# An AdaLN block with RWKV attention and an FFN: the r product in split form, k and v read from PSUM, the residual added by an accumulating DMA, another stage order

### What does this kernel compute?

```python
# x: (8, 1024, 512); the six modulation rows come from c (8, 512) and wmod
h = layernorm(x) * (1 + ca) + sa
xx = pad(h)[:, :-1]                                # h shifted by one token
xk = h * mix_k + xx * (1 - mix_k)                  # likewise xv, xr
k, v, sr = xk @ Wk.T, xv @ Wv.T, sigmoid(xr @ Wr.T)
w = -exp(time_decay)
for t in range(T):                                 # per channel; a = b = 0, p = -1e38 first
    q = max(p, u + k[t])
    y[t] = (exp(p - q) * a + exp(u + k[t] - q) * v[t]) / (exp(p - q) * b + exp(u + k[t] - q))
    q = max(p + w, k[t])
    a = exp(p + w - q) * a + exp(k[t] - q) * v[t]
    b = exp(p + w - q) * b + exp(k[t] - q)
    p = q
x = x + ga * ((sr * y) @ Wo.T)
h = layernorm(x) * (1 + cb) + sb
x = x + gb * ffn(h)        # two products, 512 -> 4096 -> 512, with gelu; only the first 2048 tokens get one
```

### What does the change do?

The r product is split as k and v are (`SPLIT` 2 to 3), each of the three mixes has its own buffer, and the rests are written over the mix that they come from. The copies of k and v are gone: the scan, the subtraction and the two multiplications by v read PSUM, and TensorE waits for those readers before it writes k or v again. The gate is no longer multiplied into Wo but into the output product as it leaves PSUM. For the residual SyncE copies x to the output in DRAM, and GpSimd's queue adds the gated product to it with an accumulating DMA. The weights of the output and the numerator have two buffers. The transposes of a step and its k product for the second pair move ahead by one stage on TensorE, and the order on ScalarE and VectorE is new. Cut to its core:

```diff
-SPLIT = 2
+SPLIT = 3
+        whole = sb("whole", [P, SPLIT, CT, ST])
+        mix_lo = nc.alloc_sbuf_tensor_at("mix_lo", [P, SPLIT, CT, ST], F32R, offset=whole_at)
+        mix = [whole[:, 0], whole[:, 1], whole[:, 2]]
...
 # SyncE
-            def residual(step, wait_stored):
-                if wait_stored:
-                    sp.wait_ge(out_stored, step * 16)
-                sp.dma_start(xres[:], x_rows[...]).then_inc(xres_loaded, 16)
-                sp.wait_ge(res_ready, step * 4 + 4)
-                sp.dma_start(out_rows[...], xres[:]).then_inc(out_stored, 16)
+            def residual(step, half, second):
+                if second:
+                    sp.wait_ge(out_stored[1], step * 16)
+                sp.dma_start(out_tokens[bass.ds(step, 1)], x_tokens[bass.ds(step, 1)]).then_inc(x_copied[half], 16)
 # GpSimd
+            def add_to_out(step):
+                pool.wait_ge(x_copied[step % 2], step // 2 * 16 + 16)
+                for t in range(0, TT_, 2):
+                    pool.wait_ge(res_ready, step * 4 + t + 2)
+                    pool.dma_start(out_rows[step, :, t:t + 2], xres[:, t:t + 2], accum_op=ALU.add
+                                   ).then_inc(out_stored[t // 2], 16)
 # ScalarE, one step
                     if ahead:
-                        modulate(s + 1, nb, range(0, 2), False)
+                        modulate(s + 1, nb, range(CT), False)
+                        mixprods(s + 1, 0, range(CT), True)
                     evacuate_r(u, behind)
                     if ahead:
-                        mixprods(s + 1, 0, range(0, 2), True)
-                    log_den(u)
-                    evacuate_kv(u + 1, 1, 0, True)
...
+                        mix_leading(s + 1, 0)
+                    log_den(u, 0)
+                    inverse(u, 0)
                     state_weights(u + 1, 1)
...
+                        mixprods(s + 1, 2, range(CT), True)
                         state_weights(u + 2, 0)
-                        evacuate_kv(u + 2, 0, 1, True)
-                        output_weight(u + 2, 0, True)
+                        mix_leading(s + 1, 2)
+                        output_weight(u + 2, 0, 0, True)
 # TensorE
-                        pe.wait_ge((k_ready, v_ready, r_taken)[m], u)
+                        pe.wait_ge((kp_ready, n2_ready, r_taken)[m], u)
+                        if m == MV:
+                            pe.wait_ge(e2v_ready, u)
...
                     project(s, h, 1, u + 1, range(1, 3), True)
                     if behind:
                         out_project(s - 1, b - 1 + h, 1 - h, range(0, 2), ahead)
...
                     if behind:
                         out_project(s - 1, b - 1 + h, 1 - h, range(2, 4), ahead)
                     if ahead:
-                        project(s + 1, 1 - h, 0, u + 2, range(1, 3), True)
+                        project(s + 1, 1 - h, 0, u + 2, range(1, 2), True)
+                    if not last:
+                        transposes(s + 2, h, range(0, 2), behind)
+                    if ahead:
+                        project(s + 1, 1 - h, 1, u + 3, range(0, 1), True)
+                    if not last:
+                        transposes(s + 2, h, range(2, 4), True)
+                    if ahead:
+                        project(s + 1, 1 - h, 0, u + 2, range(2, 3), True)
 # VectorE
             def weighted_values(u, q):
-                dve.wait_ge(v_ready, u + 1)
+                dve.wait_ge(in_psum[1], u + 1)
                 dve.wait_ge(den_state, u * 2 + 2)
-                nc.vector.tensor_tensor(ha[:], ha[:], vb[:, q], ALU.mult).then_inc(e2v_ready, 1)
+                nc.vector.tensor_tensor(ha[:], ha[:], proj[1][:], ALU.mult).then_inc(e2v_ready, 1)
+                dve.wait_ge(gw_ready, u + 1)
+                nc.vector.tensor_tensor(num[:, q], gw[:, q], proj[1][:], ALU.mult).then_inc(n2_ready, 1)
-            def gate_projection(b):
-                for c in range(CT):
-                    nc.vector.tensor_tensor(wo_ga[:, c], per["wT"][:, MO - SPLIT, c], gate[:], ALU.mult
-                                            ).then_inc(wo_ready, 1)
-                    nc.vector.tensor_tensor(xres[:, t], misc[:, t % 2], xres[:, t], ALU.add).then_inc(res_ready, 1)
+                    nc.vector.tensor_tensor(xres[:, t], misc[:, t % 2], gate[:], ALU.mult).then_inc(res_ready, 1)
...
+                    full_denominator(u + 1, 1)
                     if ahead:
                         state_start(u + 2, 0, 1 - h)
+                        mix_rest(s + 1, 1, (0, 2))
                         running_max(u + 2, 0)
                     if behind:
+                        residual(s - 1, b - 1 + h, range(2, 4), not first)
...
+                    if ahead:
+                        add_shifted(s + 1, 2, range(CT))
+                    numerator(u + 1, 1, 1)
+                    output(u + 1, 1, 1, h, s, not first)
+                    if ahead:
+                        mix_rest(s + 1, 2, (0, 2))
```

More of the change, by code:

```diff
@@ L74, in attention @@
         mix_hi = sb("mix_hi", [P, SPLIT, CT, ST], F32R)
-        mix_lo = sb("mix_lo", [P, SPLIT, CT, ST], F32R)
-        whole = sb("whole", [P, 2, CT, ST])
-        mix = [whole[:, 0], whole[:, 1], whole[:, 1]]
+        whole_at = nc.sbuf_base
+        whole = sb("whole", [P, SPLIT, CT, ST])
+        mix_lo = nc.alloc_sbuf_tensor_at("mix_lo", [P, SPLIT, CT, ST], F32R, offset=whole_at)
+        mix = [whole[:, 0], whole[:, 1], whole[:, 2]]
         state = sb("state", [P, 2, 3, 2, ST + 1])
[L79 to L84, removed]
+        kp_er = sb("kp_er", [P, 2, 2, ST])
+        kp, er = kp_er[:, 0], kp_er[:, 1]
+        num = sb("num", [P, 2, 2, ST])
+        gw = sb("out_weight", [P, 2, 2, ST])
         state_bufs = sb("state_bufs", [P, 2, 2, ST])
         e1, ha = state_bufs[:, 0], state_bufs[:, 1]
-        gw = sb("out_weight", [P, 2, ST])
         yT = sb("yT", [P, 2, CT, ST])
@@ L94, in attention @@
         chan_rows = state_bufs[0:5 * CT, 0, 0, 0:P]
-        w_raw = [t[:].rearrange("p a b c -> p (a b) c") for t in (k_bufs, vb, r_bufs)] + [wo_ga[:]]
-        wmod1 = whole[:].rearrange("p m c t -> p (m c t)").rearrange("p (k n) -> p k n", k=CT)
+        w_raw = [t[:].rearrange("p a b c -> p (a b) c") for t in (gw, num, kp_er)] + [yT[:, 0]]
+        wmod1 = whole[:, 0:2].rearrange("p m c t -> p (m c t)").rearrange("p (k n) -> p k n", k=CT)
         wmod_ga = yT[:, 1]
@@ L99, in attention @@
         mod_rows = ha[0:B, 0:2, :]
-        gate_rows, gate_abs = wo_ga[0:B, 0:2, :], wo_ga[0:B, 2:4, :]
+        gate_rows, gate_abs = xres[0:B, 0:2, :], xres[0:B, 2:4, :]
         pair1 = state[:, 1].rearrange("p a i t -> p (a i t)")
@@ L148, in attention @@
         x_loaded = [sem("x_loaded0"), sem("x_loaded1")]
-        xres_loaded = sem("xres_loaded")
+        x_copied = [sem("x_copied0"), sem("x_copied1")]
         gate_loaded = sem("gate_loaded")
-        out_stored = sem("out_stored")
+        out_stored = [sem("out_stored0"), sem("out_stored1")]
         mod_ready = sem("mod_ready")
@@ L195, in attention @@
         out_rows = out.rearrange("(s t p) c -> s p t c", t=TT_, p=P)
+        x_tokens = io["x"].rearrange("(s t) c -> s t c", t=ST)
+        out_tokens = out.rearrange("(s t) c -> s t c", t=ST)
         block = ctx.enter_context(nc.Block())
@@ L251, in batch @@
                         load_gate(b)
-                    if not first and h == 0:
-                        sp.wait_ge(wo_ready, b * 4)
+                    if not first and h == 1:
+                        sp.wait_ge(res_ready, b * 8)
                         load_gate(b)
@@ L265, in batch @@
                     if not (first and h == 0):
-                        residual(s - 1, not first)
+                        residual(s - 1, 1 - h, not first)
             batch(0, True, 2)
@@ L272, in _ @@
             batch(B - 1, False, 0)
[L274 to L280, removed]
+            residual(STEPS - 1, 1, True)
         @block.gpsimd
@@ L292, in _ @@
                                pattern=[[-1, P]], channel_multiplier=1).then_inc(ident_ready, 1)
+            def add_to_out(step):
[4 more added lines that the diff above has]
+                                   ).then_inc(out_stored[t // 2], 16)
+            for s in range(STEPS - 1):
+                add_to_out(s)
+            step = STEPS - 1
+            pool.wait_ge(x_copied[1], B * 16)
+            for t in range(TT_):
+                pool.wait_ge(res_ready, step * 4 + t + 1)
+                pool.dma_start(out_rows[step, :, t], xres[:, t], accum_op=ALU.add).then_inc(out_stored[t // 2], 16)
+            for half in range(2):
+                pool.wait_ge(out_stored[half], (step + 2) * 16)
         @block.scalar
@@ L332, in mixprods @@
             def mixprods(s, m, cs, old):
[L334 to L342, removed]
+                if old:
+                    act.wait_ge(in_psum[m], s * 2)
                 for c in cs:
@@ L356, in mix_leading @@
```

(170 more changed lines are left out.)

30 lines of the change are left out of this document (4 added, 26 removed).

### What does the profiler show before the change?

How to read it: one execution, slowest core, us unless ns; L and a number is a source line. 1 busy time by engine, 2 the same in 40 slices (tenths; PEclk the granted TensorE clock), 3 DMA queues, 4 the chain that set the end, 5 groups by cost and what they waited for, 6 DMA issues and landing times. The chain is left out here.

```text
span 1644.0 us, 17248 instructions
## 1 busy us (share of the span) xinstructions
PE 1580.9 (96%) x6085; PEld 1113.7 (68%) x6085; DVE 1076.0 (65%) x1409; ACT 917.8 (56%) x1251; POOL 8.3 (1%) x14
## 2 busy tenths in 40 slices
PE   5989999999999999999999599999999999999997
PEld 3655666566665666565663488888888888888886
DVE  4899999999999999999894643232323332333336
ACT  4787887878878888888862562232323232222221
POOL 0000000000000000000000000000000000000000
PEclk9999999999999999999999799999999999999999
DMA  7001221112211122111311401010000000000212
GB/s 282 26 8 52 84 77 56 53 51 83 77 33 58 69 83 77 32 51 51 109 52 71 159 26 52 1 50 2 26 26 26 27 26 26 26 26 3 87 51 102
DMA packets 48277, 93.62 MB, mean 57 GB/s; under 512 B 3892, under 2 KB 3912, under 8 KB 48224
## 3 DMA queue, kind: packets, MB, share of 16 engines
q1 hardware_dynamic: 48224, 92.88, 16.3%
HBM read 71.87 MB, written 21.00 MB: 56 GB/s over the span
## 5 line engine op out<-in xcount | busy, mean ns | idle before, releaser
L1083 ACT ACTIVATE h_raw<-up 128x512 f32<-128x512 f32 x128 | 76.5, 597 | 470.0 <-PE up L1175 469.3
L1244 DVE TENSOR_TENSOR h_lo<-h_raw,h_hi 128x512 fp32r<-128x512 f32 x128 | 88.4, 692 | 242.3 <-ACT h_hi L1088 242.3
L528 PE MATMUL proj<-whole,wT 128*128 128x512 f32 x512 | 225.0, 593 | 2.0 <-DVE whole L707 2.0
L1254 DVE TENSOR_TENSOR y<-down,y 128x512 f32<-128x512 f32 x128 | 88.3, 691 | 211.7 <-PE down L1193 211.7
L546 PE MATMUL misc<-wo_ga,yT 128*128 128x512 f32 x512 | 225.1, 593 | 1.4 <-DVE wo_ga L794 1.4
L523 PE MATMUL proj<-mix_hi,wT_hi 128*128 128x512 f32 x512 | 215.5, 421 | 6.8 <-DVE mix_lo L714 6.8
L1173 PE MATMUL up<-xT_hi,w_hi 128*128 128x512 f32 x512 | 201.0, 393 | 5.1 <-issue 3.8
L524 PE MATMUL proj<-mix_lo,wT_hi 128*128 128x512 f32 x512 | 203.1, 397 | 0.0
L525 PE MATMUL proj<-mix_hi,wT_lo 128*128 128x512 f32 x512 | 203.1, 397 | 0.0
L1191 PE MATMUL down<-w_hi,h_hi 128*128 128x512 f32 x512 | 199.5, 390 | 0.9 <-ACT h_raw L1115 0.9
L1175 PE MATMUL up<-xT_hi,w_lo 128*128 128x512 f32 x512 | 200.1, 391 | 0.0
(11 more groups left out here) (123 smaller groups left out, 2207.9 us busy)
## 6 DMA issues: line engine op xcount, KB each, us to landing
xin<-in_x SPq DMA_DIRECT2D x16, 1024.0 KB, 5.4
xres<-in_x SPq DMA_DIRECT2D x16, 1024.0 KB, 7.4
ffn_wraw<-in_w SPq DMA_DIRECT2D x16, 1024.0 KB, 5.4
out<-xres SPq DMA_DIRECT2D x15, 1024.0 KB, 4.7
x<-out SPq DMA_DIRECT2D x4, 1024.0 KB, 7.3
out<-y SPq DMA_DIRECT2D x16, 256.0 KB, 2.0
y<-out SPq DMA_DIRECT2D x3, 1024.0 KB, 12.0
whole<-in_wmod SPq DMA_DIRECT2D x1, 2048.0 KB, 14.5
```

The costliest lines, as they stand in the source:

```text
L528: last = nc.tensor.matmul(proj[m][:, i], per["wT"][:, m - SPLIT, c, d * P:(d + 1) * P], mix[m][:, c], start=(c == 0), stop=(c == CT - 1))
```

### What were the times without the change?

| | before |
|---|---|
| device time, median of three (range) | 1645.86 us (1644.88 to 1646.19) |
| the profiled execution: its time, its span | 1645.78 us, 1644.0 us |
| TensorE matmul (PE) busy | 1580.9 us, 96% |
| VectorE (DVE) busy | 1076.0 us, 65% |
| ScalarE (ACT) busy | 917.8 us, 56% |
| mean DMA traffic over the span | 57 GB/s |

### What was predicted before the run?

The prediction took the limit to pass from TensorE to VectorE: at best 16 us gained over 16 steps, about half lost in waits, 8 us left, less 1 us at the ends, about 7 us: 1639 us, between 1624 and 1656.

### Faster or slower?

The edit hardly moved the run time (-0.26%).

The changed kernel takes 1641.69 us, the median of 10 runs, against 1646.13 us before: 4.4 us less, a ratio of 0.9974 with a 95% interval of 0.9964 to 0.9984. The execution that was profiled took 1644.51 us, so its span of 1642.7 us lies some 3 us above the typical one.

The account below looks back on a forecast made before the run.

Parts of the forecast that it names:

- TensorE's own saving: Attention step on TensorE: two split r blocks of 5.7 us instead of 7.03 save 2.6 us, leaving about 49.0 us.
- VectorE's work: Attention step on VectorE: 49.4 us plus 2.4 for two subtractions, less 1.25 for gating Wo, gives 50.6 us.
- The waits that remain: Attention steps: waits between the engines and for PSUM banks lose about half of the 16 us gain, 8 us left.
- the 1 us margin: Attention step: it can fall from 51.6 to 50.6 us at best, 16 us over 16 steps.
- The danger that I named: Attention steps: PSUM banks wait for VectorE, its 2.2 us waits stay, step 52.8 us, about 1666 us; slower had 0.25.
- The step before: Attention step of the old kernel: 51.6 us, from r product blocks starting at 496.87 and 548.48 us.
- 8 us left over 16 steps: Attention steps: of at most 16 us gained over 16 steps, about half remains after waits.
- The start and the end: Extra splitting of Wr ahead of the first step and accumulating stores behind the last: perhaps 1 us together.

### Why the sum came out close though two of its terms were missed

The main cause of the measured outcome: the change takes work from TensorE, which was the limit of the attention part, and gives some to VectorE, which was nearly full, and VectorE becomes the limit before most of TensorE's gain is used. A step went from 52.06 to 51.16 us. With a third of the r products left out, 3.7 us a step less for TensorE, the step stayed at 51.16 us and the time at 1641.9 us, where the changed kernel has 1641.7; with the layer-norm statistics taken over 8 columns, 2 us a step less for VectorE, the step fell by 1.98 us and the time to 1612.4 us. In the changed kernel VectorE is busy 118.85 us of 120.

- **TensorE's own saving** was forecast at 2.6 us a step, to 49.0 us. With VectorE relieved TensorE ran without idle time at 49.18 us a step, and with r back in fp32 at 51.62 us, so the saving is 2.4 us. The 49.0 us came out; the saving was 0.2 us too large, as a length that overlaps the next product was set against a distance from start to start.
- **VectorE's work** was forecast at 50.6 us a step, with two subtractions more, the gating of Wo gone, and reads of PSUM at no cost. Busy 118.85 of 120 us in a step of 51.16 is 50.7 us. The subtraction that reads k takes 1225 ns from PSUM and 1225 ns from SBUF. The total is right, though two small misses cancel in it: 114.95 of 120 us in the true step before, 52.06 us, is 49.9 us and not 49.4, so VectorE gained 0.8 us a step and not 1.15.
- **The waits that remain** were put at about half of the 1 us margin, 0.5 us a step. VectorE idles 1.15 of 120 us, 0.5 us a step. Right. The danger that I named, banks held in PSUM and waits as long as before (2.2 us a step), did not come: TensorE waits 5.8 us for VectorE and 7.9 us for ScalarE between 300 and 780 us, but that is the slack of the engine that is no longer the limit, as with VectorE relieved TensorE was busy for all of these 480 us.
- **The step before** was read as 51.6 us from two r products, one step apart. Steps alternate there between 51.4 and 52.8 us; over twelve steps the mean is 52.06 us. So the forecast "8 us left over 16 steps" was too small: 15 steps, from the first scan of the denominators in the first step to that in the last, brought 13.8 us. This term of the sum was mis-sized.
- **The start and the end** were put at "perhaps 1 us together". They cost 12.5 us in the two profiled executions: 5.6 us ahead of the first step, 3.7 us in the last step, 3.2 us between the last residual and the FFN (1.5 us of the first is a modulation product that was slow in that one execution). This is the step of the prediction that failed. Shown by run: with r back in fp32 the running maximum starts at 54.94 us and, where r is split, at 59.8 and 60.2 us in two other runs, so the split of the third weight and of the first r mix costs about 5 us once; with the last residual alone added on VectorE and stored plainly, the time fell by 2.1 us to 1639.6 us. The loss in the last step is read from the trace and was not tried: in one output product TensorE waits 3.2 us for VectorE's residual and then takes 2.9 us more for the 16 records behind the wait, with the granted clock down to 0.50, less 2.4 us gained ahead of them.
- The two misses point in opposite directions, and so 1639 us was 2.7 us from the 1641.7 measured. That it came so close is luck; that VectorE becomes the limit, at about 51.1 us a step, is not.

Of the parts of the change, the split of r alone is worth 1.9 us in all: with r in fp32 and the rest kept, the kernel took 1643.6 us with TensorE at 100%. The split removes 2.4 us a step of TensorE's work, and 0.46 us of it arrives.

### What carries over to other kernels?

When two engines are as close as here (119.3 and 115.0 of 120 us busy before the change), price a change on both, and take the larger total as the new step: work moved off the first engine is paid for only down to the total of the second. Take the step's length over many steps, as neighbouring ones can differ. A gain of under 2% in a loop of 16 steps was here hardly larger than what went ahead of the loop and behind it, so the first operands, the last wait and the last store belong in the sum with prices of their own.

### What did the runs show of the hardware that I had not expected?

- An accumulating store from GpSimd's queue landed in 4.0 us where the plain one took 2.0, at 256 KB each. Between 300 and 780 us no compute engine is shown waiting for it; at the end of the attention part, loading x, adding it on VectorE and storing plainly was 2.1 us faster.
- TensorE's granted clock fell after waits of a few us, and whether that cost time depended on what was the limit there. With a third of the r products left out it averaged 0.97 between 420 and 540 us (1.00, the level of 2.4 GHz throughout, in the changed kernel). After a wait of about 4 us in each step, 16 records of the output product took 8.83 us in place of 7.14, and the step was 51.16 us in both kernels. In the last step of the changed kernel, where VectorE's last residuals wait for TensorE, the same number of records took 9.93 us after a wait of 3.2 us, with the clock down to 0.50 (1.2 GHz). In the last step with r in fp32 they took 8.80 us after a wait of 1.9 us, and with the statistics over 8 columns 7.10 us after one of 3.2 us.
